# Second attention: the causal mask of the row maxima moves from bfloat16 products on TensorE to an add on VectorE

## The diff under test

The triangle in bfloat16, its copy by halves (four transfers), and the twelve mask products of a pair are gone. GpSimd makes one float32 triangle. VectorE adds it in place in PSUM before it reduces a part: 128 partitions by 512 elements for part 0, by 256 for parts 1 and 2. The reduction waits for the add by a semaphore of the same engine.

```diff
-        TRI = sb("b_triangle_halves", [P, 2, 3 * P], BF16)
+        CAUSAL = sb("b_causal", [P, P], F32)
...
-            sp.wait_ge(masks_set, 6)
-            for half in R:
-                for h in R:
-                    sp.dma_start(TRI[h * DB:(h + 1) * DB, half], TRIANGLE[half * DB:(half + 1) * DB]).then_inc(halves_in, 16)
...
+                nc.gpsimd.affine_select(out=CAUSAL[:], in_=CAUSAL[:], compare_op=ALU.is_ge, fill=MASKED, base=0,
                                         pattern=[[-1, P]], channel_multiplier=1).then_inc(masks_set, 1)
...
-                        nc.tensor.matmul(to[:, h, at:at + n], QH[r][row, qt * P:(qt + 1) * P], KH[r][row, 0:n],
-                                         start=(qt != 1), stop=False, skip_group_check=True)
-
-                for half in R:
-                    for h in R:
-                        row = slice(h * DB, (h + 1) * DB)
-                        if part == 0:
-                            where = to[:, h, :].rearrange("p (a n) -> p a n", n=P)[:, 0:TT:TT - 1, :]
-                            last = nc.tensor.matmul(where, TRI[row, half, 0:P], TRI[row, half, P:].rearrange("p (a n) -> p a n", n=P),
-                                                    start=False, stop=(half == 1), skip_group_check=True)
-                        else:
-                            last = nc.tensor.matmul(to[:, h, qt * P:(qt + 1) * P], TRI[row, half, 0:P], TRI[row, half, P:2 * P],
-                                                    start=False, stop=(half == 1), skip_group_check=True)
+                        last = nc.tensor.matmul(to[:, h, at:at + n], QH[r][row, qt * P:(qt + 1) * P], KH[r][row, 0:n],
+                                                start=(qt != 1), stop=True, skip_group_check=True)
                 last.then_inc(sm_filled, 1)
...
                 src = max_banks(i, part)
+                last_keys = src.rearrange("p h (a n) -> p h a n", n=P)
+                last_keys = last_keys[:, :, 0:TT:TT - 1] if part == 0 else last_keys[:, :, part + 1:part + 2]
+                causal = CAUSAL[:].unsqueeze(1).unsqueeze(1).broadcast_to(list(last_keys.shape))
+                if i == 0 and part == 0:
+                    dve.wait_ge(masks_set, 7)
+                nc.vector.tensor_tensor(last_keys, last_keys, causal, ALU.add).then_inc(sm_masked, 1)
+                dve.wait_ge(sm_masked, 3 * i + part + 1)
```

More of the change, by code:

```diff
@@ L200, in program @@
         SPREAD = sb("b_spread_den", [P, TT, P], F32)
-        TRIANGLE = sb("b_triangle", [P, 3 * P], BF16)
-        EYE = TRIANGLE[:, 0:P]
-        MQ = TRIANGLE[:, P:].rearrange("p (a n) -> p a n", n=P)
-        TRI = sb("b_triangle_halves", [P, 2, 3 * P], BF16)
+        CAUSAL = sb("b_causal", [P, P], F32)
         NM = NMW
@@ L264, in program @@
         masks_set = sem("masks_set")
-        halves_in = sem("b_halves_in")
+        sm_masked = sem("b_sm_masked")
         wqk_ready = sem("wqk_ready")
@@ L538, in masks @@
             def masks():
-                nc.gpsimd.memset(MQ, MASKED).then_inc(masks_set, 1)
+                nc.gpsimd.memset(CAUSAL[:], 0.0).then_inc(masks_set, 1)
                 nc.gpsimd.memset(SPREAD[:], 1.0).then_inc(masks_set, 1)
                 nc.gpsimd.memset(GATHER[:], 0.0).then_inc(masks_set, 1)
[L543 to L547, removed]
+                pool.wait_ge(masks_set, 3)
+                nc.gpsimd.affine_select(out=CAUSAL[:], in_=CAUSAL[:], compare_op=ALU.is_ge, fill=MASKED, base=0,
                                         pattern=[[-1, P]], channel_multiplier=1).then_inc(masks_set, 1)
@@ L1086, in _ @@
             pe.wait_ge(F.xt_hi, F.count(0, 1))
-            pe.wait_ge(masks_set, 9)
-            pe.wait_ge(halves_in, 64)
+            pe.wait_ge(masks_set, 7)
             pe.wait_ge(ones_set, 3)
```

## The program it belongs to

```python
x = x + attn_a(layernorm(x))          # 16 heads of 8, rotary, no mask
x = x + 0.5 * ffn(layernorm(x))
h = layernorm(x)                      # second attention: 16 heads of 64, causal
scores = (h @ Wq + bq) @ (h @ Wk + bk).T / 8
masked = where(tril, scores, -100000)
x = x + (softmax(masked) @ (h @ Wv + bv)) @ Wo + bo
x = x + 0.5 * ffn(layernorm(x))
```

## The kernel as it stood

| what | value |
|---|---|
| time, median of 3 runs | 225.88 us (225.77 to 226.61) |
| span of the profiled execution | 224.6 us (its slowest core) |
| granted TensorE clock | 1.000 on every core |
| busy over the span | PE 92%, DVE 61%, ACT 56%, POOL 48% |
| stretch 155 to 165 us, busy | PE 9.89, DVE 6.06, ACT 5.08, POOL 4.95 us |
| one turn, PE starts | maxima part 0 at 157.59, part 1 at 159.80, scores part 2 at 160.37, maxima part 2 at 161.42, first product with values at 161.88, turning of maxima at 163.88 |
| next turn | begins about 10.2 us after this one |

### One profiled run, no edit

One profiled execution on the slowest core, in us unless ns is written; L12 is line 12 of the kernel. 1 busy time (PEld: TensorE's weight loads), 2 busy tenths in 40 slices (PEclk: granted clock), 3 DMA queues, 4 the chain that ended last, 5 costly groups with the idle time before them and its releaser, 6 DMA issues.

```text
span 224.6 us, 4876 instructions; the slowest of 8 cores (223.0 to 224.6 us)
## 1 busy us (share of the span) xinstructions
PE 207.7 (92%) x1808; PEld 141.3 (63%) x1808; DVE 137.4 (61%) x296; ACT 124.8 (56%) x247; POOL 107.0 (48%) x161
## 2 busy tenths in 40 slices
PE   6688989899999999989799999999999999988995
PEld 6667656554564453638776766576677776664984
DVE  3677888996987856401745745474747556335561
ACT  2126896685775847875176555654535354535071
POOL 8466089999950005900351053828264462821261
PEclk9999999999999999999999999999999999999999
DMA  5989301010011000000000000625334251600001
GB/s 117 292 263 306 150 3 47 3 46 0 3 47 38 0 4 0 4 0 3 0 0 0 3 0 6 41 12 40 22 29 31 19 41 12 41 7 0 1 3 47
DMA packets 9512, 9.45 MB, mean 42 GB/s; under 512 B 1296, under 2 KB 7440, under 8 KB 9360
## 3 DMA queue, kind: packets, MB, share of 16 engines
q1 hardware_dynamic: 9488, 9.13, 22.7%
HBM read 6.31 MB, written 0.26 MB: 29 GB/s over the span
## 4 chain that ended last, share of the span: by engine, by line
PE 46%; POOL 17%; issue 16%; DVE 4%; ACT 3%; POOLq 0%; ACTq 0%
PE bank L768 7%; PE bank L730 7%; POOL a_probs L606 6%; PE bank L777 6%; POOL a_probs L598 6%; POOL a_probs L590 3%; PE bank L856 3%; PE bank L969 2%; PE bank L1005 1%; PE bank L879 1%; PE bank L980 1%; PE bank L997 1%; PE bank L736 1%; PE bank L718 1%; PE bank L685 1%
## 5 line engine op out<-in xcount | busy, mean ns | idle before, releaser
L1416 DVE TENSOR_REDUCE a_neg_max<-bank 128x1 f32<-128x512 f32 x64 | 41.3, 683 | 8.2 <-PE bank L730 7.8
L1199 ACT ACTIVATE a_probs<-bank 128x512 f32<-128x512 f32 x64 | 35.5, 600 | 15.2 <-PE bank L768 14.0
L1264 ACT ACTIVATE a_probs<-bank 128x1024 f32<-128x1024 f32 (+1 forms) x24 | 22.0, 952 | 20.6 <-PE bank L969 19.9
L590 POOL TENSOR_SCALAR_AFFINE_SELECT a_probs<-a_probs 128x256 f32<-128x256 f32 (+1 forms) x24 | 11.2, 484 | 45.5 <-ACT a_probs L1264 45.5
L561 POOL TENSOR_TENSOR f_rstd<-f_var,minus_half 128x2 f32<-128x2 f32 x8 | 5.5, 706 | 43.7 <-DVE f_var L1460 43.7
L1534 DVE TENSOR_REDUCE a_neg_max<-bank 128x2 f32<-128x768 f32 (+1 forms) x16 | 17.5, 1092 | 8.4 <-PE bank L937 7.9
L980 PE MATMUL bank<-a_probs,x_all 128*64 128x512 f32 (+3 forms) x128 | 20.8, 445 | 0.0
L736 PE MATMUL bank<-a_select 128*128 128x256 f32 x118 | 18.6, 287 | 0.0
L777 PE MATMUL bank<-a_probs,a_v_stack 128*32 128x512 f32 x128 | 17.9, 604 | 0.7 <-ACT a_probs L1199 0.7
L736 PEld LDWEIGHTS bank<-a_select 128*128 128x128 f32 x118 | 16.8, 190 | 1.7 <-ACT a_select L1280 0.8
L1249 ACT ACTIVATE b_q<-bank,later_consts 128x512 fp32r<-128x512 f32 x10 | 6.9, 688 | 14.4 <-PE bank L903 14.3
(11 more groups left out here) (203 smaller groups left out, 514.1 us busy)
## 6 DMA issues: line engine op xcount, KB each, us to landing
x_all<-in_x_all SPq DMA_DIRECT2D x3, 512.0 KB, 10.7
a_probs<-b_recip_den SPq DMA_DIRECT2D x48, 32.0 KB, 3.4
b_raw<-in_wqk_b SPq DMA_DIRECT2D x1, 1024.0 KB, 12.2
wide_consts<-in_wide SPq DMA_DIRECT2D x1, 704.0 KB, 11.9
x_all<-in_x_all SPq DMA_DIRECT2D x2, 256.0 KB, 4.1
fc_q<-in_fc_q SPq DMA_DIRECT2D x2, 256.0 KB, 11.4
b_raw<-in_wv_b SPq DMA_DIRECT2D x1, 512.0 KB, 8.7
b_wo<-in_wo SPq DMA_DIRECT2D x1, 512.0 KB, 9.6
```

What stands on the lines that cost most here:

```text
L590: last = nc.gpsimd.affine_select(out=to, in_=to, compare_op=ALU.is_ge, fill=0.0, base=0, pattern=[[0, 4 // len(blocks)], [1, P]], channel_ ...
L1199: nc.scalar.activation(PR[kt][:, p, :], score_bank(n)[:], ACT.Exp, scale=SCALE_A).then_inc(exp_done, 1)
L1264: nc.scalar.activation(to, src, ACT.Exp, scale=SCALE_B).then_inc(b_exp, 1)
L1416: nc.vector.tensor_reduce(NMW[g % 2][:, qt, 32 * p:32 * p + 1], pM[n % 3][:], AX.X, ALU.max, negate=True)\
```

## Timing with the edit

New time over old: 1.0303, so slower.

The kernel after takes 233.22 us (median of four runs, 232.59 to 233.99), against 225.82 us for the kernel before beside it (225.34 to 226.61): ratio 1.0303, 95% interval 1.0259 to 1.0346, about 6.8 us slower. A ratio here is an estimate over the executions of both kernels and not the quotient of their medians, which lie 7.4 us apart; a difference given with a ratio is that ratio times the time of the kernel before. The profiled execution spans 230.9 us on its slowest core, 6.3 us more than before, at a granted clock of 1.000 on every core. In two of the four executions one core had a granted clock of 0.993 and the time was 1.3 us above the other two; the profile is from the others.

The account below looks back on a forecast made before the run. TensorE's work looked like the bound in the second attention, with the order within a turn deciding. Full turns 4.0 us, first two 0.5 and 1.0, ahead of them 0.3: +5.8 us; predicted 231.5 us, range 228.8 to 233.5.

Parts of the forecast that it names:

- no room at this place: VectorE runs without a break from the reciprocal through first reductions and normalization; slack before TensorE's next maxima about 0.2 us.
- The strongest opposing case: TensorE's occupancy, not the reductions, sets the turns; most mask-product time comes back, 221 us; faster by over 0.5%: chance 0.05.
- The full turns: In each full turn the adds delay part 2's fill about 1 us and the turning of the maxima 0.8 us.
- the credit for the mask products: Between part 2's fill and the product with the values, the removed mask products give back 0.2 us.
- The number of full turns: Five full turns at 0.8 us each, 4.0 us in all, with nothing later in the turn giving it back.
- The first pairs: About 0.5 and 1.0 us for the first two turns, and an estimated 0.3 us ahead of the turns.

## Review

### Why the prediction held, and where its terms were off

**The main cause.** The kernel became 3.0% slower (about 6.8 us) because VectorE's adds stand between TensorE's fill of the two banks and their release, a chain that had next to no slack: before, the reductions ended at 159.56 and 161.26 us and TensorE's next fills began at 159.80 and 161.42 us. With the adds TensorE waits 0.67 and 0.58 us at these two places of a turn. (A turn scores one pair of heads and finds the maxima of the next; there are seven, and the last five are called full.) The adds alone are worth 4.1% or 9.3 us: with them taken out of the new kernel the ratio to the kernel before was 0.9892. The mask products' end gave back only 1.1% or 2.4 us. The Trainium skill, in "PSUM — Partial Sum Buffer", section "PSUM bank collisions raise a hardware error", says that two engines may not touch one bank in the same 32 partitions at a time, other columns of it included; the hand-over seen here, in which TensorE fills part 1 only after VectorE has read all of part 0 (the reduction ends at 163.69 us, the fill begins at 163.75 us), goes with that, and no run here tried to break it.

**Place and not load.** The forecast said that VectorE, though idle for over a third of a turn, would have no room at this place. That is shown. With the three adds of a turn (1.60 us) done where VectorE waits for the projections, one operand still in PSUM, the ratio was 0.9915 (0.9888 to 0.9942), beside 0.9892 (0.9858 to 0.9926) without adds, and a full turn took 9.91 us, beside 9.92 us. In the chain the adds cost about 1.2 us of every full turn, the difference of 11.15 and 9.92 us. What stays open is whether writing back into PSUM has a price of its own: the adds outside the chain wrote to SBUF.

**What the mask products were worth.** Their groups showed 7.8 us of busy time, and the forecast took only 0.2 us a turn as coming back. Right in kind: taken out with nothing in their place, they shortened a full turn by 0.3 us and the kernel by 2.4 us; put on top of the adds they cost 2.5 us. The busy time of TensorE in a turn fell by 0.29 us only with nothing in their place (10.12 to 9.83) and by 0.22 us with the adds (9.90), so most of what their group showed overlapped their neighbours. The strongest opposing case, TensorE's occupancy as the limit with 221 us, had to have most of the 7.8 us back and did not come about.

**The full turns.** Forecast: the first reductions end 0.5 us behind the point where part 1 was filled before, part 2 is filled 1 us later, the first product with the values starts 0.8 us later, as the mask products in front of it (0.2 us) are gone, and a turn grows by 0.8 us. Measured, from the start of the turn: the fill of part 1 starts at 2.80 us (2.21 before), that of part 2 at 4.77 (3.83 before), the first product with the values at 5.19 (4.29 before), the turning of the maxima at 7.20 (6.29 before), and a turn grows by 0.91 us. The delay up to part 2's fill was right to 0.06 us. The 0.1 us that is missing was the credit for the mask products: the first product with the values came 0.46 us after the start of part 2's fill before and 0.42 us after it now, so 0.04 us came back there and not 0.2. In the kernel without any mask, where this fill does not wait, the distance was 0.35 us; why it is longer behind a wait is not shown. The adds of 256 elements took 0.43 us and not 0.36 to 0.4, but the step to the reduction took 0.03 us and not 0.06, so that together they cost what was forecast.

**The number of full turns.** The forecast counted five at 0.8 us. Four cost 0.9 us each; the fifth, the last one, which has no projections, cost 0.12 us, because in the kernel before TensorE already waited 0.72 us there for GpSimd's denominator sums. This was the one place where a wait absorbed the delay, and the forecast said that nothing would. The two misses nearly cancel: 3.74 us measured against 4.0.

**The first pairs.** Forecast: 0.5 us for the first turn, 1.0 us for the second and 0.3 us ahead of them. Measured: 0.64, 1.36 and 1.03 us. The last was the most mis-sized term; it had been estimated without a row. Pair 0's chain of three fills, adds and reductions is hidden behind only two groups of products of the value projection, and TensorE waited 0.84 us for the last reduction. With the add of part 0 alone left out, this stage was 0.76 us shorter.

**What each add costs.** The three parts of a pair's maxima have one add each. Part 0's (0.68 us, eight times) costs 5.4 us: without it the ratio was 1.0065. Part 2's costs 1.9 us (1.4 us by the lengths of the stages) and nothing in the full turns, where the output product covers it: without it the ratio was 1.0217 and the full turns stayed at 11.14 to 11.16 us. Part 1's add was not taken out alone; the 2.0 us that are left of the 9.3 us would be its share only if the shares add up.

**The total.** The predicted 231.5 us is 5.6 us above the 225.88 us measured earlier (its terms add up to 5.8 us). The stages that the terms stand for grew by 6.77 us (1.03 + 0.64 + 1.36 + 3.62 + 0.12), which agrees with about 6.8 us by the ratio; the spans of the profiles differ by 6.3 us, because the slowest core of the kernel after came to the second attention 0.56 us earlier. So the mechanism held, save in the last turn, and the sum was about 1 us short. The measured 233.22 us lies near the upper end of the range, 228.8 to 233.5 us.

### What to carry to other kernels

An engine with a third of its time idle can still be the wrong place for an additional pass: look at what stands between the filling of a buffer and its release, and put the pass's length against the slack there, here 0.2 us against adds of 0.7 and 0.45 us. Price a removed group of matmuls by the start of what follows it, or by TensorE's busy time in the whole turn, and not by the group's own busy time: 7.8 us of it was worth 2.4 us here. When a delay is summed over the turns of a loop, look at the last turn by itself, since it has less work and other waits.

### What the runs showed of the hardware

In these runs an elementwise VectorE add with both operands in SBUF disturbed GpSimd and was disturbed itself. The two runs did three adds of 512, 256 and 256 elements in a turn, outside the chain, once with both operands in SBUF and once with one in PSUM. The 512-element add took 1106 ns on average in the first form and 681 ns in the second; in seven of its eight executions in the first form GpSimd was at work beside it, first on an addition and then on selections. For pair 0, with GpSimd idle, the same three adds from SBUF took 1.60 us together, as with an operand from PSUM, and 2.26 us in a full turn. GpSimd's selections of 256 elements took 686 ns beside the first form and 408 ns beside the second. Groups by form, first with both operands in SBUF, then with one in PSUM:

```profile
L580 POOL TENSOR_SCALAR_AFFINE_SELECT a_probs<-a_probs 128x256 f32<-128x256 f32 x16 | 10.6, 686 | 1.8 <-ACT a_probs L1242 1.8
L1523 DVE TENSOR_TENSOR b_beside<-b_causal 128x512 f32<-128x512 f32 x8 | 8.8, 1106 | 0.0
```

```profile
L580 POOL TENSOR_SCALAR_AFFINE_SELECT a_probs<-a_probs 128x256 f32<-128x256 f32 x16 | 6.1, 408 | 1.8 <-ACT a_probs L1243 1.8
...
L1523 DVE TENSOR_TENSOR b_beside<-bank,b_causal 128x512 f32<-128x512 f32 x7 | 4.8, 681 | 0.0
```

On the whole kernel the first form read 1.0013 and the second 0.9915 against the kernel before, at the same place in VectorE's order (the first also had one more set of adds, for pair 0; from pair 0's maxima to the second fill of turn 0, across that set, the two took 7.24 and 7.23 us). The Trainium skill, in "SBUF — State Buffer", section "Who interferes with whom", says that a VectorE instruction with two SBUF inputs contends with a GpSimd instruction that reads SBUF, and one with at most one SBUF input, outside the 2-port perf modes, does not. Both halves agree with these rows: 1106 and 686 ns against 681 and 408 ns.
